# Third gather: in the last two of its 32 steps TensorE selects twelve of 32 columns and GpSimd gathers 20

**Profiler page.** How to read it: one execution, slowest core, us unless ns; L and a number is a source line. 1 busy time by engine, 2 the same in 40 slices (tenths; PEclk the granted TensorE clock), 3 DMA queues, 4 the chain that set the end, 5 groups by cost and what they waited for, 6 DMA issues and landing times. The chain is left out here.

```text
span 4598.0 us, 47652 instructions
## 1 busy us (share of the span) xinstructions
PE 2495.6 (54%) x9416; PEld 1798.8 (39%) x9416; DVE 3337.8 (73%) x9750; ACT 1863.2 (41%) x5930; POOL 2830.7 (62%) x2820
## 2 busy tenths in 40 slices
PE   0512212211138995765555555526599999999500
PEld 0311111111126773254444444415467667676300
DVE  8658788887765876688898888867466666666627
ACT  2134444444436341167777777735222222222000
POOL 3567777777731013477777777734477777777640
PEclk9955555555569997855555555556699999999755
DMA  3268888888846501356666666631122222222116
GB/s 98 74 239 313 305 300 301 306 306 315 306 161 262 230 21 48 132 194 221 222 221 221 222 220 220 216 132 20 36 59 60 62 57 65 61 55 61 46 51 238
DMA packets 246026, 767.63 MB, mean 167 GB/s; under 512 B 69075, under 2 KB 133965, under 8 KB 216077
## 3 DMA queue, kind: packets, MB, share of 16 engines
q1 hardware_dynamic: 121228, 518.93, 29.7%
q0 software_dynamic: 115632, 237.42, 18.2%
q10 hardware_dynamic: 8912, 8.79, 0.6%
HBM read 479.47 MB, written 285.46 MB: 166 GB/s over the span
## 5 line engine op out<-in xcount | busy, mean ns | idle before, releaser
L1996 POOL DMA_INDIRECT g1e_kv<-kvtable,g_src x782 | 825.6, 1056 | 242.8 <-issue 236.4
L2308 POOL DMA_INDIRECT x1l_ge<-rtable,x1e_src x832 | 805.3, 968 | 269.4 <-issue 251.7
L1092 POOL DMA_INDIRECT g0e_zg<-ztable,g_src x782 | 791.8, 1012 | 243.5 <-issue 238.0
L2068 ACT ACTIVATE g1e_kv<-g1e_kv 128x32 f32<-128x32 f32 x3128 | 690.5, 317 | 0.0
L2022 PE MATMUL g1e_pe<-g_wedge,g1e_eat 64*128 64x128 f32 x1564 | 414.8, 439 | 450.6 <-DVE g1e_kv L2105 428.7
L2022 PEld LDWEIGHTS g1e_pe<-g_wedge,g1e_eat 64*128 64x128 f32 x1564 | 350.1, 324 | 534.9 <-issue 526.3
L1201 PE MATMUL g0e_pt<-g0e_dg,g0e_xn 128*128 128x128 f32 x200 | 60.0, 455 | 752.1 <-ACT g0e_dg L1230 723.1
L1181 DVE SCALAR_TENSOR_TENSOR g0e_ob<-g0e_ob,g0e_wd,g0e_zg 128x256 f32<-128x256 f32 x782 | 381.7, 488 | 42.5 <-ACT g0e_zg L1261 16.0
L2536 PE MATMUL x1l_py<-x1r_w,l_room 128*128 128x256 f32 x1600 | 388.7, 387 | 27.3 <-DVE x1l_yb L2375 27.3
L1201 PEld LDWEIGHTS g0e_pt<-g0e_dg,g0e_xn 128*128 128x128 f32 x200 | 46.6, 321 | 781.0 <-ACT g0e_dg L1230 750.9
L2536 PEld LDWEIGHTS x1l_py<-x1r_w,l_room 128*128 128x128 f32 x1600 | 305.6, 193 | 113.5 <-DVE x1l_yb L2375 40.5
(11 more groups left out here) (470 smaller groups left out, 5274.3 us busy)
## 6 DMA issues: line engine op xcount, KB each, us to landing
gat_sums<-g0e_ob SPq DMA_DIRECT2D x46, 2193.0 KB, 8.4
g0e_ea<-in_edge_attr SPq DMA_DIRECT2D x46, 2176.0 KB, 14.5
msg_sums<-g1e_ob SPq DMA_DIRECT2D x46, 1156.0 KB, 4.6
qfirst<-f_zero SPq DMA_DIRECT2D x46, 1088.0 KB, 27.4
g1e_qd<-qfirst SPq DMA_DIRECT2D x46, 1088.0 KB, 5.3
expert_outputs<-x1l_yb SPq DMA_DIRECT2D x40, 640.0 KB, 3.0
x1g_y<-expert_outputs SPq DMA_DIRECT2D x10, 2560.0 KB, 9.6
g1e_ea<-in_edge_attr SPq DMA_DIRECT2D x46, 544.0 KB, 6.7
```

The lines of the kernel that those rows point to most:

```text
L1092: pool.indirect_dma_start(zg[h][:, k, :], None, ztable, bass.IndirectOffsetOnAxis(ap=g.src[:, col:col + 1], axis=0)).then_inc(z_got[h], 16)
L1996: pool.indirect_dma_start(kv[t % KV][:, k, 0:2 * MSG], None, kvtable, bass.IndirectOffsetOnAxis(ap=g.src[:, col:col + 1], axis=0)).then_in ...
L2068: ins = act.activation(vv, vv, ACT.Copy, scale=kv[t % KV][:, k, 2 * MSG + a:2 * MSG + a + 1])
L2308: pool.indirect_dma_start(ge[k][:, c, :], None, table, bass.IndirectOffsetOnAxis(ap=src[:, col:col + 1], axis=0)).then_inc(got[k], 16)
```

**Old kernel.**

| | before |
|---|---|
| median of 3 runs | 4600.87 us |
| the profiled execution's own time | 4599.9 us |
| its span | 4598.0 us |
| busy over the span: VectorE (DVE) | 3337.8 us, 73% |
| GpSimd (POOL) | 2830.7 us, 62% |
| TensorE (PE) | 2495.6 us, 54% |
| ScalarE (ACT) | 1863.2 us, 41% |
| mean granted TensorE clock, share of full speed | 0.702 |
| POOL, the 832 gathers of this stage (L2308) | 805.3 us busy, 251.7 us of idle before them put down to issue |
| 3290 to 4000 us: PE / DVE / POOL busy, clock | 678.57 / 456.92 / 539.75 us, 0.98 |
| 4310 to 4357 us: PE / DVE / POOL busy, clock | 7.59 / 25.20 / 28.64 us, 0.57 |

**Reference program.**

```python
h = (x_flat @ W_gat).reshape(M, HEADS, NUM_EXPERTS)
a_src = (h * att_src).sum(-1)
a_dst = (h * att_dst).sum(-1)
e = jax.nn.leaky_relu(a_src[src] + a_dst[dst], negative_slope=0.2)
e_max = jax.ops.segment_max(e, dst, num_segments=M)
ee = jnp.exp(e - e_max[dst])
denom = jax.ops.segment_sum(ee, dst, num_segments=M)
alpha = ee / (denom[dst] + 1e-16)
msg = h[src] * alpha[:, :, None]
agg = jax.ops.segment_sum(msg, dst, num_segments=M).reshape(M, HEADS * NUM_EXPERTS) + b_gat
...
for ei in range(NUM_EXPERTS):
    hh = jax.nn.gelu(x @ W1[ei] + b1[ei], approximate=False)
    out = out + g[..., None] * (hh @ W2[ei] + b2[ei])
```

**Change tried.** In steps 30 and 31, GpSimd gathers 20 columns in place of 26, and TensorE and VectorE select twelve in place of six. The twelve further columns make two more rounds of six, so that four rounds in all lie in or next to the last two steps: step 30's usual one (still inside the last turn), then step 30's second, step 31's usual one, and step 31's second. The last three come after the turns. VectorE makes the one-hot matrices of rounds 32 and 33 there too (`make(turns, n + 2, ...)`), and the sync engine spreads their lists. The list itself gets twelve more columns in the stage before.

```diff
+LATE = 2
...
             for t in range(steps):
                 k = t % 3
                 pool.wait_ge(done, t + 1)
-                for c in range(BYPOOL):
+                for c in range(BYPOOL if t < steps - LATE else BYPOOL - BYPE):
...
             with sp.Fori(0, turns) as i:
                 turn(i)
+            spread(turns, 2)
+            spread(turns, 3)
             store(turns, 0)
             store(turns, 1)
...
-            def score(i, t0):
+            def score(i, t0, firsts=(BYPOOL,)):
...
-                h = ge[k][:, BYPOOL:BC2, 0:F]
-                ln.link(v.tensor_tensor(dots, h, att[:, 0, :].rearrange("p (o f) -> p o f", o=1)
-                                        .to_broadcast([P, BYPE, F]), ALU.mult))
-                ln.link(v.tensor_reduce(ge[k][:, BYPOOL:BC2, F:T], dots.rearrange("p c (h e) -> p c h e", h=GH), AX.X, ALU.add))
-                v.wait_ge(got[k], (i + 1) * (16 * BYPOOL))
+                for c in firsts:
+                    h = ge[k][:, c:c + BYPE, 0:F]
+                    ln.link(v.tensor_tensor(dots, h, att[:, 0, :].rearrange("p (o f) -> p o f", o=1)
+                                            .to_broadcast([P, BYPE, F]), ALU.mult))
+                    ln.link(v.tensor_reduce(ge[k][:, c:c + BYPE, F:T], dots.rearrange("p c (h e) -> p c h e", h=GH), AX.X, ALU.add))
+                v.wait_ge(got[k], (i + 1) * (16 * BYPOOL) - (len(firsts) - 1) * 16 * BYPE)
...
             turn(turns - 1, False)
-            score(turns, 0)
-            for c in range(BYPE):
-                take(SELS * turns + BYPE + c, 1, c)
+            late = (BYPOOL - BYPE, BYPOOL)
+
+            def take_late(n, k, to):
+                for c in range(BYPE):
+                    take(SELS * turns + (n + 1) * BYPE + c, k, c, to)
+                    if n < LATE and c % HALF == HALF - 1:
+                        make(turns, n + 2, c // HALF)
+
+            take_late(0, 0, late[0])
+            take_late(1, 1, late[1])
+            score(turns, 0, late)
+            take_late(2, 1, late[0])
             total(turns, 0)
-            score(turns, 1)
+            score(turns, 1, late)
             total(turns, 1)
...
             body(turns - 1, False)
-            for c in range(BYPE):
-                m = SELS * turns + BYPE + c
-                pe.wait_ge(sel_read, m - 1)
-                pick(turns, 1, c, m)
+            for n in range(LATE + 1):
+                for c in range(BYPE):
+                    m = SELS * turns + (n + 1) * BYPE + c
+                    pe.wait_ge(sel_read, m - 1)
+                    pick(turns, n + 1, c, m)
...
-        picks = C2 // BC2 * BYPE
+        picks = (C2 // BC2 + LATE) * BYPE
...
-                    ln.mark(v.tensor_scalar(steps(lowi), ids, 255, None, ALU.bitwise_and))
-                    ln.mark(v.tensor_scalar(steps(chunki), ids, 8, None, ALU.logical_shift_right))
+                    def split(to, t, c):
+                        ln.mark(v.tensor_scalar(rounds(lowi)[:, to, :], ids[:, t, c], 255, None, ALU.bitwise_and))
+                        ln.mark(v.tensor_scalar(rounds(chunki)[:, to, :], ids[:, t, c], 8, None, ALU.logical_shift_right))
+
+                    usual, more = slice(BYPOOL, BC2), slice(BYPOOL - BYPE, BYPOOL)
+                    split(slice(0, last), slice(0, last), usual)
+                    split(last, last - 1, more)
+                    split(last + 1, last, usual)
+                    split(last + 2, last, more)
```

More of the change, by code:

```diff
@@ L2310, in _ @@
             for k in range(3):
-                pool.wait_ge(got[k], 16 * BYPOOL * ((steps - k + 2) // 3))
+                late = sum(BYPE for t in range(steps - LATE, steps) if t % 3 == k)
+                pool.wait_ge(got[k], 16 * (BYPOOL * ((steps - k + 2) // 3) - late))
         @block.sync
@@ L2391, in make, with take @@
                     v.sem_inc(rep_used, 1)
-            def take(m, k, c):
+            def take(m, k, c, to=BYPOOL):
                 v.wait_ge(selected, m + 1)
@@ L2398, in take @@
                 v.sem_inc(sel_read, 1)
-                ln.link(v.tensor_reduce(ge[k][:, BYPOOL + c, 0:F], kept.rearrange("p a f -> p f a"), AX.X, ALU.add))
+                ln.link(v.tensor_reduce(ge[k][:, to + c, 0:F], kept.rearrange("p a f -> p f a"), AX.X, ALU.add))
             def select(i, n):
@@ L2877, in list_picks, with rounds @@
                 def list_picks():
-                    ids = src[:].bitcast(I32).rearrange("p (t c) -> p t c", c=BC2)[:, :, BYPOOL:]
-                    def steps(x):
+                    ids = src[:].bitcast(I32).rearrange("p (t c) -> p t c", c=BC2)
+                    last = C2 // BC2 - 1
+                    def rounds(x):
                         return x[:].rearrange("p (t c) -> p t c", c=BYPE)
-                    ln.mark(v.tensor_scalar(steps(lowi), ids, 255, None, ALU.bitwise_and))
-                    ln.mark(v.tensor_scalar(steps(chunki), ids, 8, None, ALU.logical_shift_right))
+                    def split(to, t, c):
[6 more added lines that the diff above has]
+                    split(last + 2, last, more)
                     ln.settle()
@@ L3147, in l1_ffn @@
                 att = s1.sb("att", [P, 2, F])
-                chunk = s1.sb("chunk", [P, C2 // BC2 * BYPE])
-                picked = nc.dram_tensor("picked", (C2 // BC2 * BYPE * P,), F32, kind="Internal").ap()
+                chunk = s1.sb("chunk", [P, (C2 // BC2 + LATE) * BYPE])
+                picked = nc.dram_tensor("picked", ((C2 // BC2 + LATE) * BYPE * P,), F32, kind="Internal").ap()
                 dv = s1.sem("dv")
```

**Forecast.** GpSimd bounds the old tail, VectorE the new one: 25.8 us added against 18.9 us of waits removed, about 7 us longer, plus half a microsecond for lists and TensorE's start, gives 4608.4 us, 8 in 10 between 4604.5 and 4614.0.

**Outcome.** Change in run time: +0.23%.

The changed kernel is slower by 0.23%: 4611.87 us, median of 18 runs, against 4601.47 us of the kernel before in 18 runs beside it; ratio 1.0023, 95% interval 1.0015 to 1.0030. In a second, later comparison the ratio was 1.0018 (1.0009 to 1.0027; 11 runs against 25).

A forecast was written before the change was run, and what follows sets the result against it.

The forecast's parts named there:

- GpSimd bounds the old tail, and the change takes its waits off: After the last turn, VectorE's waits of 4.15 and 14.76 us for gathers should vanish, taking 18.9 us off the path.
- What is put in is VectorE's work, and more of it than was taken out: In the tail, 25.8 us of added work, nearly all VectorE's, against 18.9 us removed: about 7 us longer, VectorE the bound.
- A take: In the tail on VectorE: 1.6 us from one take to the next, so twelve more are 19.1 us.
- A round of one-hot matrices: In the tail on VectorE: 2.5 us a round with gaps, 5.0 us for the two further rounds.
- The further work in the two scores: In the scores of steps 30 and 31: two short operations more in either, about 1.1 us together.
- lists and TensorE's start: In the tail: lists to be spread should land in time; half a microsecond allowed for them and TensorE's start.
- The longer list: In the stage before: six small operations in the list of picks may add 0.6 us.
- TensorE's clock, the rival: In the tail: TensorE slow for all sixteen picks, setting the pace for 43 us, kernel about 4615 us; no separate chance given.
- The size: Whole kernel: 4608.4 us, slower by 0.16%; chances 0.04 faster by over 0.2%, 0.62 within 0.2%, 0.34 slower by over 0.2%.

**Why the prediction was right, and which of its steps were off.**

The tail is what follows the ten turns, from the end of step 29's scan to the end of step 31's. There the change takes away 18.9 us in which VectorE waited for GpSimd's gathers, and puts 24.7 us of VectorE's own work (twelve takes, two rounds of one-hot matrices, longer scores) in their place; the tail went from 46.4 to 53.0 us. That is the main cause of the 10.4 us measured (ratio 1.0023, interval 1.0015 to 1.0030). The prediction was 4608.4 us, 7.5 us slower; 4611.87 was measured, inside its range of 4604.5 to 4614.0.

**GpSimd bounds the old tail, and the change takes its waits off.** This held. VectorE waited 4.2 and 14.8 us for the last gathers of steps 30 and 31; in the changed kernel both waits are gone. With twelve gathers cut and nothing put in their place the tail was 31.5 us and the kernel 16 us faster (ratio 0.9965, interval 0.9953 to 0.9977).

**What is put in is VectorE's work, and more of it than was taken out.** This held: with the takes added and all the gathers left in place, the tail was 54.2 us, 1.2 more than the changed kernel's 53.0, with no wait for a gather in either, and the kernel 12 us slower than before (ratio 1.0026, interval 1.0013 to 1.0038). In the changed kernel the last gather is issued 24 us before its result is asked for; most of the 15 us that GpSimd saves is spare.

**The terms.** A take (VectorE masks one picked column and sums it) was put at 1.6 us and is 1.60. A round of one-hot matrices was put at 2.5 us and costs 2.15, so the two rounds were put 0.7 us too high: 0.9 us for the first half (4330.18 to 4331.08) and 1.25 for the second (4335.86 to 4337.11). The further work in the two scores was put at 1.1 us and is 1.2 (0.58 each, 4348.81 to 4349.39). Together 19.2 + 4.3 + 1.2 = 24.7 us against 18.9 taken out, 5.8 us. Waits for picks rose from 1.0 to 1.5 us, and one gap inside a take was 0.50 us rather than 0.15: 6.6, against 6.5 measured. The prediction allowed half a microsecond for lists and TensorE's start, and these last two are 0.85. The longer list was put at 0.6 us and takes 0.6. The costlier half of a take is the reduction, 0.83 us for 400 values a partition against 0.57 for the multiplication of as many. The Trainium skill, in "VectorE: DVE Perf Modes", section "Rules for kernel authors", calls the reduction VectorE's slowest operation and advises to consider restructuring where it is on a hot path. The trace agrees so far as the reduction is the longer half of every take.

**TensorE's clock, the rival.** The prediction's rival was that TensorE, slow after its pause, stays slow for all sixteen picks of the tail. After the pause at the end of the turns TensorE did run at half clock (granted 0.51 of full speed, the 1.2 GHz level), up to 4330.1 us; then the granted clock was 0.96. What neither the prediction nor its rival had is a second slow stretch: while VectorE scored step 30, TensorE paused again, and from about 4353 to 4357 us the granted clock was 0.50, then 0.99. The two stretches cost VectorE 0.70 and 0.79 us of waits for picks, 1.5 us in all. The 6.6 us more that the rival put on it (4615 us against 4608.4) did not come. The Trainium skill, in "TensorE: Matmul & The Clock Gate", section "Part 1: The HAM clock gate", gives the same two levels, 1.2 GHz when idle and 2.4 GHz when busy, and the trace agrees.

**The size.** Against 7.5 us forecast, 10.4 us were measured, with an interval of 7 to 14 us, and in a second comparison about 8 us (ratio 1.0018, interval 1.0009 to 1.0027, that is 4 to 12 us). The forecast lies in both intervals, so that its sum is too small is not shown. Its chances were less well placed: it gave 0.62 to a change of at most 0.2% and 0.34 to a slowdown of more. The first comparison (0.23%) fell on the less likely side, the second (0.18%) on the other, and both intervals reach across the line.

**What the sum leaves out.** It has no term for the ten turns, whose program is the same, yet in the two traces of the changed kernel turns and tail together took 7.8 and 11.4 us more than in the first trace of the kernel before (1068.2 us), of which the tail is 6.5 and 6.2. Most of the rest is GpSimd's own gathers, before the change acts. Its first gather of step 30 came 992.0 us after the stage's first gather in the kernel before, and 993.8 and 996.7 us after it in the changed kernel, and on GpSimd nothing but gathers lies between, at most 0.32 us apart. Counted from that gather to the end of the tail, three traces with the old tail took 76.1, 76.2 and 76.4 us, two of the changed kernel 82.2 and 82.9, and one with the changed tail and the old list 82.9: 6 to 7 us of cost each time. As GpSimd's gathers set the end of the old tail, the 1.8 and 4.7 us that they came late would by an estimate have lengthened the kernel before as well. Whether the longer list plays a part in their lateness was not tested for itself; with that list alone the gather came after 992.8 us, 0.8 later than in the first trace of the kernel before.

A smaller part may be slack that went with the waits. In the kernel with only the longer list added, the turns ended 31.5 us after that first gather and not 29.7 as before; the two waits were shorter by 2.6 us, and turns and tail together took 1069.0 us against 1068.2. With the new tail no wait for a gather is left to take up such a delay. In the changed kernel the turns ended 29.2 and 30.3 us after that gather, so this is a matter of 1 us; no experiment set the turns' length by hand.

What stays open: why the same 780 gathers were busy for 753.0 us in one trace and 759.5 in another. With the longer list alone the kernel was 1.0004 of before (0.9995 to 1.0013), and with the changed tail but the old list also 1.0004 (0.9993 to 1.0016) with more spread between runs; neither is sharp enough to share out the last 2 to 3 us of the medians. The second gather, an earlier stage with the same program in both kernels, took 9.4 us more in the first trace of the changed kernel than in that of the kernel before. That can't be laid on the change: in a later trace of the kernel before it took 1111.9 us in place of 1062.0.

**What to carry to other kernels.**

When work moves from an engine that is waited for to the one that waits, compare the wait with the whole of the work that takes its place, piece by piece: here 24.7 us of work took the place of 18.9 us of waiting. Twelve columns were too many for that. The wait before step 31 alone was 14.8 us, and six takes, a round of matrices and the further scores would by an estimate from the same rows fill about 12 (9.6 + 2.15 + 0.6); that split was not tried. And before a difference between two traces is laid on a change, find the last point up to which both programs are the same, and count from there: here turns and tail together differed by 7.8 and 11.4 us, and from the first gather of step 30 on by 6.1 and 6.8.

**What the runs showed of the hardware.**

- A gather of this stage mostly costs GpSimd 1.25 us, in the old tail and in the new one: 0.94 to 0.95 us busy and 0.30 us to issue. The mean is 0.97 us busy, as some take up to 1.8. The last one of the kernel before lands 2.4 us after its start (started at 4346.53 us, VectorE goes on at 4348.90). The Trainium skill, in "DMA: Bandwidth & Descriptors", section "Anatomy of one DMA — SWDGE (gpsimd) path", gives about 2.0 us of fixed cost for a transfer that GpSimd issues; by that the trace agrees roughly, being 0.4 us above it.
- In the tail of the changed kernel TensorE's granted clock was at half again after a second pause: 0.51 after 6.9 us without a weight load, 0.96 once the picks had run for a while, 0.50 after a pause of 5.4 us, then 0.99.
- The same gathers of the second gather stage took 1062.0 us from first to last in one trace and 1111.9 us in a later one of the same kernel, while the third stage stayed within 0.6 us (1068.2 and 1067.6 us). VectorE's wait for gathers between the start of that stage and the start of the third rose from 115.0 to 163.9 us. The kernel's median went from 4601.5 to 4648.5 us with it.
